# Decoder layer with cross attention: TensorE's cross stage in steps of two key tiles

### Which function is being tuned?

```python
Q, K, V = heads(query @ wq + bq), heads(key @ wk + bk), heads(value @ wv + bv)
scores = einsum('bhqd,bhkd->bhqk', Q, K) / sqrt(8)
attn = softmax(scores + log(weights + 1e-20))
x = x + einsum('bhqk,bhkd->bhqd', attn, V).reshape(B, S, 128) @ wo + bo
```

### What was edited?

TensorE works through a group in steps of two tiles, with the thirteenth tile a step of its own. In a step it issues the column scores of both tiles, all ring jobs of both tiles (scores and others alike), and then the values of the step before. The special order of the last two groups of the last batch goes. The ring jobs keep their order and their banks. The buffers stay: two halves of S, four of probs, three ring banks. ScalarE's copy of the finished U comes after the exponential of the group's second tile, where it came after the first.

```diff
+STEPS = [tuple(range(k, min(k + 2, KT))) for k in range(0, KT, 2)]
...
+                def ring_job(kind, a, b, g, use, k, r, first, marks):
+                    if kind == "scores":
+                        a, ahead = a
+                        if a == 0:
+                            pe.wait_ge(load_in[(g + ahead) % G],
+                                       (b + 1 + (g + ahead) // G) * (16 * NL))
+                        scores_rows(use + k, r, (g + ahead) % G, a, True)
+                    elif kind == "maxima":
+                        turn_maxima(use + k, r, b * G + g + 2)
+                    elif kind == "sums":
+                        marks["sums"] = use + k
+                        tensor_sums(pe, filled, evac, drained, use + k, ring[r], ub[(g - 1) % 2],
+                                    b * G + g, ident)
...
+                def step_values(b, g, step, first):
+                    for kt in step:
+                        values(b * UNITS + g * KT + kt, g, kt, None if first and g == 0 else b * G + g)
+
                 def batch(b, first, last):
-                    use, k = base(b, first), 0
+                    use, k, marks = base(b, first), 0, {}
                     for g in range(G):
-                        for kt in range(KT):
-                            u = g * KT + kt
-                            tail = last and g >= G - 2
-                            if not tail or u == (G - 2) * KT:
-                                scores_columns(b, u, first)
-                            jobs = cross_ring(g, kt, first, last)
-                            for kind, a in jobs:
-                                if kind != "scores":
-                                    break
...
-                                scores_rows(use + k, (start_bank(first) + k) % 3, (g + ahead) % G, a, True)
-                                k += 1
-                            if tail and u + 1 < UNITS:
-                                scores_columns(b, u + 1, first)
-                            if u > 0:
-                                pg, pk = divmod(u - 1, KT)
-                                values(b * UNITS + u - 1, pg, pk, None if first and pg == 0 else b * G + pg)
...
+                        for n, step in enumerate(STEPS):
+                            for kt in step:
+                                scores_columns(b, g * KT + kt, first)
+                            for kt in step:
+                                for kind, a in cross_ring(g, kt, first, last):
+                                    ring_job(kind, a, b, g, use, k, (start_bank(first) + k) % 3, first, marks)
+                                    k += 1
+                            if n > 0:
+                                step_values(b, g, STEPS[n - 1], first)
+                            elif g > 0:
+                                step_values(b, g - 1, STEPS[-1], first)
                             elif not first:
-                                values(b * UNITS - 1, G - 1, KT - 1, None)
...
+                                step_values(b - 1, G - 1, STEPS[-1], False)
...
-                        if kt == 0 and not (first and g == 0):
-                            evacuate((g - 1) % G, b * UNITS + u, None if first and g < 3 else b * G + g - 2)
+                        if kt == 1 and not (first and g == 0):
+                            evacuate((g - 1) % G, b * UNITS + g * KT, None if first and g < 3 else b * G + g - 2)
```

More of the change, by code:

```diff
@@ L1194, in scores_columns @@
                     mm.then_inc(scored, 1)
+                def ring_job(kind, a, b, g, use, k, r, first, marks):
[11 more added lines that the diff above has]
+                                    b * G + g, ident)
+                    elif kind == "turn":
+                        marks["turned"] = use + k
+                        tensor_turn(pe, filled, drained, use + k, marks["sums"], a, ring[r], y, ident)
+                    else:
+                        tensor_output(pe, filled, drained, use + k, marks["turned"], a, ring[r], yT, wo)
@@ L1196, in batch @@
+                def step_values(b, g, step, first):
+                    for kt in step:
+                        values(b * UNITS + g * KT + kt, g, kt, None if first and g == 0 else b * G + g)
                 def batch(b, first, last):
-                    use, k = base(b, first), 0
+                    use, k, marks = base(b, first), 0, {}
                     for g in range(G):
-                        for kt in range(KT):
-                            u = g * KT + kt
-                            tail = last and g >= G - 2
-                            if not tail or u == (G - 2) * KT:
-                                scores_columns(b, u, first)
-                            jobs = cross_ring(g, kt, first, last)
-                            for kind, a in jobs:
-                                if kind != "scores":
-                                    break
[L1208 to L1211, removed]
-                                scores_rows(use + k, (start_bank(first) + k) % 3, (g + ahead) % G, a, True)
-                                k += 1
-                            if tail and u + 1 < UNITS:
-                                scores_columns(b, u + 1, first)
-                            if u > 0:
-                                pg, pk = divmod(u - 1, KT)
-                                values(b * UNITS + u - 1, pg, pk, None if first and pg == 0 else b * G + pg)
-                            elif not first:
-                                values(b * UNITS - 1, G - 1, KT - 1, None)
[L1221 to L1238, removed]
```

### What does the profiler show before the change?

How to read it: one execution, slowest core, us unless ns; L and a number is a source line. 1 busy time by engine, 2 the same in 40 slices (tenths; PEclk the granted TensorE clock), 3 DMA queues, 4 the chain that set the end, 5 groups by cost and what they waited for, 6 DMA issues and landing times. The chain is left out here.

```text
span 1121.1 us, 24147 instructions
## 1 busy us (share of the span) xinstructions
PE 1035.7 (92%) x7880; PEld 481.5 (43%) x7888; DVE 846.2 (75%) x1930; ACT 601.6 (54%) x697; POOL 162.2 (14%) x231
## 2 busy tenths in 40 slices
PE   2679999994699999999999999999999999899998
PEld 1335555552133333333333333333333332688887
DVE  7946666656789988888888888888888870655555
ACT  2414444453056666666666666667666678432222
POOL 7565332232000000000000000000000000410000
PEclk9969999997599999999999999999999999699999
DMA  5454656777432112131121311312112100000000
GB/s 147 140 155 141 233 187 204 237 248 229 156 133 54 36 46 64 38 71 36 42 65 36 69 37 36 71 36 65 42 36 71 36 2 1 1 1 10 10 9 9
DMA packets 54656, 90.83 MB, mean 81 GB/s; under 512 B 7825, under 2 KB 38825, under 8 KB 54225
## 3 DMA queue, kind: packets, MB, share of 16 engines
q1 hardware_dynamic: 54608, 90.21, 28.2%
HBM read 50.46 MB, written 38.13 MB: 79 GB/s over the span
## 5 line engine op out<-in xcount | busy, mean ns | idle before, releaser
L1302 DVE TENSOR_REDUCE x_pmax<-ring 128x1 f32<-128x400 f32 (+1 forms) x1024 | 527.9, 568 | 73.2 <-PE ring L1149 53.0
L1264 ACT ACTIVATE x_probs<-S 128x1024 f32<-128x1024 f32 (+1 forms) x416 | 425.4, 1024 | 230.9 <-PE S L1192 226.8
L1149 PE MATMUL ring<-x_k,x_q 102*128 102x400 bf16 (+1 forms) x1024 | 253.7, 342 | 10.0 <-DMA x_v<-scr_v 9.7
L1169 PE MATMUL U<-x_probs,x_v 128*9 128x256 f32 (+1 forms) x3328 | 257.9, 382 | 0.2
L1192 PE MATMUL S<-x_q,x_k 108*128 108x512 bf16 (+1 forms) x832 | 253.1, 386 | 0.6 <-ACT x_probs L1264 0.2
L1149 PEld LDWEIGHTS ring<-x_k,x_q 102*128 102x128 bf16 x1024 | 100.6, 98 | 146.4 <-DVE x_pmax L1302 27.5
L1192 PEld LDWEIGHTS S<-x_q,x_k 108*128 108x128 bf16 (+1 forms) x832 | 52.7, 99 | 155.5 <-issue 147.1
L1169 PEld LDWEIGHTS U<-x_probs,x_v 128*9 128x9 f32 (+1 forms) x3328 | 49.5, 88 | 129.9 <-issue 125.4
L797 ACT ACTIVATE s_probs<-S 128x1024 f32<-128x1024 f32 x64 | 51.7, 812 | 79.8 <-PE S L737 78.7
L1278 POOL TENSOR_TENSOR x_mparts<-x_nmax,x_zero 128x8 bf16<-128x8 f32 x32 | 6.5, 202 | 606.9 <-DVE x_nmax L1306 606.9
L1512 ACT ACTIVATE e_silu<-S 128x512 f32<-128x512 f32 x64 | 38.3, 598 | 100.6 <-PE S L1447 100.4
(11 more groups left out here) (172 smaller groups left out, 909.4 us busy)
## 6 DMA issues: line engine op xcount, KB each, us to landing
scr_ks<-c_k SPq DMA_DIRECT2D x48, 400.2 KB, 6.3
x_k<-scr_ks SPq DMA_DIRECT2D x32, 600.4 KB
scr_v<-c_v SPq DMA_DIRECT2D x8, 936.0 KB, 7.6
x_v<-scr_v SPq DMA_DIRECT2D x32, 234.0 KB
c_ctx<-in_ctxT SPq DMA_DIRECT2D x8, 800.5 KB, 6.3
e_wd<-scr_ks_self SPq DMA_DIRECT2D x8, 384.0 KB, 4.0
x_q<-scr_qs SPq DMA_DIRECT2D x64, 48.0 KB
scr_qs_self<-x_k SPq DMA_DIRECT2D x10, 256.0 KB, 3.8
```

Source lines behind the costliest of these rows:

```text
L1149: pe.matmul(ring[r][:, 0:CW[c]], qb[g][rows, par, j, qt * P:(qt + 1) * P], kb[g][rows, j, CO[c]:CO[c] + CW[c]], start=True, stop=True)\
L1169: mm = pe.matmul(U[32 * t:32 * t + VW, 0:T], vv[g][0:m, kt, t, :], probs[0:m, (g * KT + kt) % 4, j, par * T:(par + 1) * T], start=(kt == 0 ...
L1264: act.activation(probs[0:m, u % 4, :, :], S[0:m, u % 2, :, :], ACT.Exp)\
L1302: dve.tensor_reduce(pmax[:, par, 2 * j + qt, c:c + 1], ring[r][:, 0:CW[c]], AX.X, ALU.max).then_inc(drained, 1)
```

### How long did it take before?

| | |
|---|---|
| median of three runs | 1120.38 us (1120.21 to 1123.4) |
| profiled execution | 1122.85 us, span 1121.1 us |
| PE busy | 1035.7 us (92%) |
| PEld busy | 481.5 us (43%) |
| DVE busy | 846.2 us (75%) |
| ACT busy | 601.6 us (54%) |
| POOL busy | 162.2 us (14%) |
| granted TensorE clock, mean | 0.958 of full speed |

### What happened to the run time?

Slower: a run takes 10.9% more time than it did.

The changed kernel takes 1244.87 us (median of 4 runs, 1242.2 to 1245.45), the kernel before 1121.56 us beside it (now also a median of four): a ratio of 1.1094, 95% interval 1.1068 to 1.1119. It is slower by 123 us. The prediction said 1250 us in a range of 1210 to 1285.

A forecast was written before the change was run, and what follows sets the result against it. The prediction took TensorE's order as the bound before and, in bursts, three ring banks with VectorE's 0.53 us a job. +107 us in 26 groups, +25 in the first batch and about +1 at the end gave 1250 us, range 1210 to 1285.

The forecast's parts named there:

- Which resource binds: In bursts of five or six ring jobs, three find free banks; the fourth and fifth wait for VectorE, 0.53 us a job.
- The gain from fewer switches: Around values, one switch before and one after saved per pair, together about 0.2 us; some 40 us over 32 groups.
- The sum: Whole kernel: +4.1 us in 26 groups (+107), +25 in the first batch's four groups, about +1 in the last two.
- Two terms: In a group after the change: 17.7 us of VectorE work plus 6.3 us of VectorE idle time, 24.0 us.
- VectorE's work in a group: 34 jobs a group at 0.53 us each (2.66 us for five), about 17.7 us.
- Its idle time: VectorE idle about 1.1 us a step, 0.6 at the single tile; some 6.3 us in a group of seven steps.
- The group before: Group time in the unchanged kernel: about 19.9 us, and 21.0 us in the first batch.
- ScalarE's later copy: ScalarE's copy of U, moved later, was to fall into ScalarE's idle time; no size given.
- A lower clock: Upward risk: a lower TensorE clock once TensorE has holes; no size or separate chance given.

### Why was the prediction right?

The kernel became 123 us slower because TensorE issues the row-score jobs of two key tiles (matmuls of 400 columns, which VectorE reduces to maxima) in one burst into three PSUM banks, used in turn, and VectorE frees a bank only every 0.48 us. TensorE, which issues such a job in 0.17 us, then waits in the burst (the fourth job 1.00 us after the first), and VectorE runs dry (1.12 us) while TensorE does two tiles' values and four column matmuls. A step of two tiles takes 3.61 us where it took 3.03. Seen from TensorE that is 0.8 us of waits, less 0.2 us for switches between kinds of work that are saved; seen from VectorE it is 2.5 us of reductions and 1.1 us of idleness. Putting the change together step by step gives the shares in that order: with values two units behind and ScalarE's copy one unit later alone, 1128.8 us (+7 over the 1121.6 of before); with column scores in pairs besides, 1164.6 (+36); with the burst besides, 1244.9 (+80). With the burst alone, in the order of before, the kernel took 1299.3 us.

Point by point:

- **Which resource binds.** The prediction took the three banks of this ring and VectorE's time for a job as the limit of a burst. Cutting each reduction from 566 to 358 ns, with half of the columns left out, brought the changed kernel to 1146.6 us (one run), though VectorE was busy for only 71% of the stretch. A ring of more than three banks, the other way to take the wait away, was not tried. An engine's share of busy time did not show that it bound the kernel; the wait of the fourth job did. The Trainium skill, Perfetto Trace Analysis, section Optimization Strategy, says that consistent bubbles on the engine that should be saturated can mean that there isn't enough SBUF or PSUM for the next tile; this trace agrees, with a 0.73 us gap in the weight loads before the fourth job of a burst. Its section Optimizing Scalar/DVE Operations says that where VectorE isn't saturated but causes bubbles on another engine, breaking up its instructions may help. Shorter reductions did, but by leaving out half of the work; the same work in more pieces was not tried.
- **The gain from fewer switches** was put at 0.2 us a pair. It is there: values of two tiles together take 0.98 us instead of twice 0.55, and the kernel with the burst but single values takes 3.84 us a pair against 3.61. The Trainium skill, TensorEngine Tiling (Array Packing), section Key Properties, says that a change of tiling mode drains TensorE; the values go to U at every 32nd partition, nine wide, four beside each other, and the scores use the whole width. The trace agrees so far as 0.43 us a unit for values behind values and 0.55 between other work show a cost at the switch; what the 0.12 us consist of, it does not show. The gain was overrun by 0.8 us of waits in the burst (1.75 us to the values instead of 0.95).
- **The sum** was +4.1 us in each of 26 groups and +25 in the first batch. Measured: +3.87 a group in the middle batches, +22.7 in the first batch (up to the fourth copy of U), +8.1 in the last two groups with score jobs, and -1.8 in the two without, where the prediction had about +1.
- **Two terms were mis-sized and cancelled.** VectorE's work in a group was put at 17.7 us for 34 jobs of about 0.53 us (exactly 0.53 would make 18.0), and that price was 2.66 us, the time of five reductions, divided by five. That span holds the last one's full 0.57 us and was partly paced by TensorE's arrivals. With banks full, banks come free 0.48 us apart, and VectorE is busy 70.6% of 24.01 us, 17.0 us. Its idle time was put at 6.3 us a group, about what four gaps of 1.1 us and three of 0.6 give, and was 7.1: in one group the four measured 1.11 to 1.32 and the three 0.69 to 0.71. So the group came to 24.0 as predicted, by 0.7 too much and 0.8 too little, and that closeness is luck. The group before was taken as 19.9 us and averages 20.14 (80.55 over four), since every fourth has the turn and output jobs; this is why +4.1 was +3.87. In the first batch the group before was put at 21.0 and was 21.4 (copies at 333.16 and 397.35, three groups), after 26.4 instead of 27.1.
- **ScalarE's later copy** was said to fall into idle time. It mostly does (a wait of 0.3 us, up to 1.2 in the first batch, then the next exponential when its scores are there), but this was too weak a reading. With the copy put back in its old place in the new order, the kernel took 1322.8 us: the copy waits 1.2 us for the last values, which now come after a burst, and holds up the exponential for which the next column scores wait.
- **A lower clock** was named as the upward risk. In the changed kernel it did not come: 1.00 throughout the steady stretch, with TensorE busy for 87% of it. It did come in the changed kernel with the copy put back (mean 0.929 of the profiled execution against 0.959).

### What carries over to other kernels?

When jobs of a fast producer and a slow consumer share n buffers, the first n of a burst find a buffer, the next waits until the consumer is through with the first, and each further one costs the consumer's time for one job; then add what the producer does until its next burst, as the consumer idles through it. Spread such jobs between the producer's other work, and group only what needs no buffer back. Take the consumer's pace from a stretch in which it is never starved, and expect that an order with less switching can lose more in waits than it saves.

### What did the runs show of the hardware?

TensorE's clock can fall with no long pause of TensorE in sight. In the changed kernel with ScalarE's copy of U put back in its old place it stood at 0.50, the lower of its two levels (1.2 and 2.4 GHz), from 637 to 643 us. The fall lies between 636 and 637 us (0.76 in that stretch), where TensorE waited 0.96 us for an exponential, the longest wait of that group, in an order in which it also waits for a bank in most bursts. The record of two tiles' values is 1.90 us long at 0.50, instead of 1.05. That wait alone does not decide it: in another batch the same wait of 0.96 us stood in the same group, and the clock stayed at 1.00:

```profile
533.29 0.60 PE L1193 MATMUL S<-x_q,x_k 108*128 108x512 bf16 x2 [0.96 <-ACT x_probs L1261]
```

That group took 26.21 us, the one with the fall 28.52. The changed kernel, with the same bursts but without the extra wait, kept 1.00 from 420 to 1000 us. What tells the groups with a fall from those without stays open. The Trainium skill, TensorE: Matmul & The Clock Gate, section What's actually happening, says that the throttled state is the default and that activity releases it; the trace agrees so far as the clock came back to 1.00 by 644 us, after 6 us at 0.50 in which TensorE was busy throughout. In the profiled execution a wait of about 1 us a group cost 33 us by itself, and the lower clock most of the 35 us beside it.
